# Values of odd heads copied by ScalarE, and the first two strips' convolution on TensorE

### What is the reference?

```python
x0 = depthwise_conv(x, kernel * mask) + x            # the layer that the change touches
y = layer_norm(x0, norm1); y = roll(y, (-3, -3))     # shifted windows of 7x7
q, k, v = split(windows(y) @ qkv_w.T)                # 8 heads of 16
a = softmax(q @ k.T * scale + bias[rel_index] + mask)
x1 = x0 + roll_back((a @ v) @ proj_w.T + proj_b)
out = x1 + gelu(layer_norm(x1, norm2) @ fc1_w.T + fc1_b) @ fc2_w.T + fc2_b
```

### What does the change do?

The odd heads' values are copied by ScalarE, directly behind the even ones, from the same bank and into the same place. For strips 0 and 1 the convolution is made on TensorE: a unit matrix is loaded, ScalarE scales it into eight diagonal matrices, one for each tap, nine matmuls with them sum up in a PSUM bank, and ScalarE copies the sum into `x0` in two pieces. VectorE begins with strip 2; the order of its first steps is written out, and from step 18 it is as before. The bias operations of VectorE stand at other places in its order. The loads of strip 1 and of the late weights change places.

```diff
@@ sync: loads
             sp.dma_start(columns_sb[:], columns).then_inc(columns_in, 16)
+            sp.dma_start(unit_sb[:], unit).then_inc(unit_in, 16)
             load_x(0)
             sp.dma_start(qkv_centre_sb[:], qkv_centre).then_inc(qkv_in, 16)
+            load_x(1)
             sp.dma_start(late_sb[:], late).then_inc(late_in, 16)
-            load_x(1)
@@ scalar
+            act.wait_ge(columns_in, 16)
+            act.wait_ge(unit_in, 16)
+            for i, (dy, dx) in enumerate(TAPS):
+                last = act.activation(tap_diag[:, i, :], unit_sb[:], ACT.Copy, scale=column("taps", 3 * dy + dx))
+            last.then_inc(diag_ready, 1)
...
+            def copy_first(n):
+                act.wait_ge(first_mm, n + 1)
+                summed = ps_all[:, FIRST_BANK[n], 0:TOK].rearrange("p (r c) -> p r c", c=SIDE)
+                rolled = strip_x0(n).rearrange("p (r c) -> p r c", c=SIDE)
+                act.activation(rolled[:, :, 0:SIDE - SHIFT], summed[:, :, SHIFT:SIDE], ACT.Copy)
+                act.activation(rolled[:, :, SIDE - SHIFT:SIDE], summed[:, :, 0:SHIFT], ACT.Copy).then_inc(first_conv, 1)
...
+            def copy_v_odd(n):
+                if n == 0:
+                    act.wait_ge(set_consts, 2)
+                act.activation(v[64:64 + N, n % VS, :, :].rearrange("p w (g e d) -> p (w g) e d", g=GROUPS, e=2)[:, :, 1, :],
+                               bank("product_v", n)[64:64 + N, :].rearrange("p (w d) -> p w d", d=HD), ACT.Copy)
...
                 on(copy_v_even, t - 15)
+                on(copy_v_odd, t - 15)
                 on(copy_k_odd, t - 15)
@@ vector
-            def copy_v_odd(n):
-                if n == 0:
-                    dve.wait_ge(set_consts, 2)
-                dve.wait_ge(v_mm, n + 1)
-                dve.tensor_copy(v[64:64 + N, n % VS, :, :].rearrange("p w (g e d) -> p (w g) e d", g=GROUPS, e=2)[:, :, 1, :],
-                                bank("product_v", n)[64:64 + N, :].rearrange("p (w d) -> p w d", d=HD)).then_inc(v_odd_ready, 1)
...
-                on(copy_v_odd, t - 16)
...
-            for t in range(STEPS):
+            tap_0(2)
...
+            tap_7(2)
...
+            tap_6(3)
+            normalise_1(0)
+            tap_7(3)
+            tap_0(4)
+            normalise_1(1)
+            tap_1(4)
+            add_table(0)
+            tap_2(4)
+            tap_0(5)
+            maxima_0(0)
+            tap_3(4)
+            normalise_1(2)
+            maxima_1(0)
+            tap_4(4)
+            sums_0(0)
+            tap_5(4)
+            tap_1(5)
+            for t in range(18, STEPS):
                 step(t)
@@ tensor
+            def first_tap(n, i):
+
+                dy, dx = (1, 1) if i < 0 else TAPS[i]
+                src = x_in[:, n, dy * WIDE:(dy + WS) * WIDE].rearrange("p (r c) -> p r c", c=WIDE)[:, :, dx:dx + SIDE]
+                return pe.matmul(ps_all[:, FIRST_BANK[n], 0:TOK].rearrange("p (r c) -> p r c", c=SIDE),
+                                 unit_sb[:] if i < 0 else tap_diag[:, i, :], src, start=i < 0, stop=i == len(TAPS) - 1)
...
+            first_tap(0, -1)
+            pe.wait_ge(diag_ready, 1)
+            first_tap(0, 0)
...
+            first_tap(0, 1)
+            first_tap(0, 2)
...
-            warm(4)
+            for i in range(3, len(TAPS)):
+                ins = first_tap(0, i)
+            ins.then_inc(first_mm, 1)
@@ tensor, centre_1, variance_1, spread_1 and product_v, each at strip 0
+                    pe.wait_ge(x_loaded[1], 16)
+                    for i in range(-1, 2):
+                        first_tap(1, i)
...
+                    first_tap(1, 2)
...
+                    first_tap(1, 3)
...
+                    for i in range(4, len(TAPS)):
+                        ins = first_tap(1, i)
+                    ins.then_inc(first_mm, 1)
...
+                    pe.wait_ge(first_conv, FIRST)
@@ tensor, transposes_0 and variance_2
-                after(pe, v_odd_ready, n + 2)
...
-                after(pe, v_odd_ready, n + 4)
```

More of the change, by code:

```diff
@@ L57 @@
 LATE = 7
+FIRST = 2
+FIRST_BANK = (4, 6)
 TAPS = [(dy, dx) for dy in range(3) for dx in range(3) if (dy, dx) != (1, 1)]
@@ L74, with build @@
 N_PAIRS = N_SCALARS + CPB_HID + REL * REL
-def build(nc, x, columns, pairs, qkv_centre, win_mask, late, rel_rows, rows_d, out):
+def build(nc, x, columns, pairs, qkv_centre, win_mask, late, unit, rel_rows, rows_d, out):
     with ExitStack() as ctx:
@@ L88, in build @@
         qkv_centre_sb = sb("qkv_centre_sb", [C, 3 * C + C])
+        unit_sb = sb("unit_sb", [C, C])
+        tap_diag = sb("tap_diag", [C, len(TAPS), C])
         late_sb = sb("late_sb", [C, C + 2 * HID + C])
@@ L222, in build @@
         conv_done = sem("conv_done")
+        unit_in = sem("unit_in")
+        diag_ready = sem("diag_ready")
+        first_mm = sem("first_mm")
+        first_conv = sem("first_conv")
         x0_hi = sem("x0_hi")
@@ L234, in build @@
         v_mm = sem("v_mm")
-        v_odd_ready = sem("v_odd_ready")
         q_mm = sem("q_mm")
@@ L363, in load @@
                     return
-                after(sp, conv_done, n - 4)
+                if n < IN + FIRST:
+                    sp.wait_ge(first_conv, n - IN + 1)
+                else:
+                    sp.wait_ge(conv_done, n - IN + 1 - FIRST)
                 load_x(n)
@@ L425, in low_1 @@
             def low_1(n):
-                pool.wait_ge(conv_done, min(n + 3, STRIPS))
+                pool.wait_ge(conv_done, min(n + 3, STRIPS) - FIRST)
                 pool.wait_ge(y_hi, n + 1)
@@ L503, in _ @@
             act.wait_ge(b_v_ready, 1)
-            def highx_1(n):
-                act.wait_ge(conv_done, n + 1)
+            def copy_first(n):
[4 more added lines that the diff above has]
+                act.activation(rolled[:, :, SIDE - SHIFT:SIDE], summed[:, :, 0:SHIFT], ACT.Copy).then_inc(first_conv, 1)
+            def highx_1(n):
+                if n < FIRST:
+                    copy_first(n)
+                    act.wait_ge(first_conv, n + 1)
+                else:
+                    act.wait_ge(conv_done, n + 1 - FIRST)
                 act.activation(x0_r[:, n % XRS, 0, :], strip_x0(n), ACT.Copy).then_inc(x0_hi, 1)
@@ L749, in tap_1 @@
             def tap_1(n):
-                dve.wait_ge(tap_done[0], n + 1)
+                dve.wait_ge(tap_done[0], n + 1 - FIRST)
                 tap(n, 1).then_inc(tap_done[1], 1)
             def tap_2(n):
-                if n == 1:
-                    late_biases()
-                dve.wait_ge(tap_done[1], n + 1)
+                dve.wait_ge(tap_done[1], n + 1 - FIRST)
                 tap(n, 2).then_inc(tap_done[2], 1)
             def tap_3(n):
-                dve.wait_ge(tap_done[2], n + 1)
+                dve.wait_ge(tap_done[2], n + 1 - FIRST)
                 tap(n, 3).then_inc(tap_done[3], 1)
             def tap_4(n):
-                dve.wait_ge(tap_done[3], n + 1)
+                dve.wait_ge(tap_done[3], n + 1 - FIRST)
                 tap(n, 4).then_inc(tap_done[4], 1)
             def tap_5(n):
-                dve.wait_ge(tap_done[4], n + 1)
+                dve.wait_ge(tap_done[4], n + 1 - FIRST)
                 tap(n, 5).then_inc(tap_done[5], 1)
             def tap_6(n):
-                if n == 0:
-                    attention_biases()
-                dve.wait_ge(tap_done[5], n + 1)
+                dve.wait_ge(tap_done[5], n + 1 - FIRST)
                 tap(n, 6).then_inc(tap_done[6], 1)
             def tap_7(n):
-                dve.wait_ge(tap_done[6], n + 1)
+                dve.wait_ge(tap_done[6], n + 1 - FIRST)
                 tap(n, 7).then_inc(conv_done, 1)
@@ L879, in _ @@
             dve.wait_ge(columns_in, 16)
-            for t in range(STEPS):
+            tap_0(2)
+            tap_1(2)
+            tap_2(2)
+            tap_3(2)
+            attention_biases()
+            tap_4(2)
+            tap_5(2)
+            tap_6(2)
+            tap_7(2)
+            tap_0(3)
+            tap_1(3)
+            tap_2(3)
+            tap_3(3)
+            late_biases()
+            tap_4(3)
+            tap_5(3)
+            tap_6(3)
[16 more added lines that the diff above has]
+            for t in range(18, STEPS):
                 step(t)
@@ L889, in warm @@
                     pe.matmul(to[:, 0:C], mean_w[:], mean_w[:], start=True, stop=True)
+            def first_tap(n, i):
[3 more added lines that the diff above has]
+                                 unit_sb[:] if i < 0 else tap_diag[:, i, :], src, start=i < 0, stop=i == len(TAPS) - 1)
             pe.wait_ge(set_consts, 1)
             warm(WARMERS)
+            pe.wait_ge(unit_in, 16)
+            pe.wait_ge(x_loaded[0], 16)
+            first_tap(0, -1)
+            pe.wait_ge(diag_ready, 1)
+            first_tap(0, 0)
             pe.wait_ge(pairs_in, 16)
@@ L1159, in _lay_out @@
         arr("L1_conv_cpb_w1").T, np.stack([np.repeat(steps, REL), np.tile(steps, REL)])], 1)
+    laid["unit"] = np.eye(C, dtype=np.float32)
```

### What did one profiled run look like?

One profiled execution on the slowest core, in us unless ns is written; L12 is line 12 of the kernel. 1 busy time (PEld: TensorE's weight loads), 2 busy tenths in 40 slices (PEclk: granted clock), 3 DMA queues, 4 the chain that ended last, 5 costly groups with the idle time before them and its releaser, 6 DMA issues.

```text
span 511.4 us, 18876 instructions; the slowest of 8 cores (508.3 to 511.4 us)
## 1 busy us (share of the span) xinstructions
PE 464.6 (91%) x8280; PEld 359.7 (70%) x8280; DVE 460.5 (90%) x779; ACT 434.5 (85%) x785; POOL 265.8 (52%) x208
## 2 busy tenths in 40 slices
PE   8675675799999999999999999999999999999997
PEld 7454554677777777777777777777777777777765
DVE  7899999899999999999999999999999999777521
ACT  4241566799999999899999999899999999998995
POOL 4236555645655566555555655666555556443420
PEclk8665799899999999999999999999999999999999
DMA  7210111012222222111122222222110111111111
GB/s 193 57 33 15 46 44 41 20 34 60 62 66 61 60 61 61 47 38 44 59 66 60 60 61 62 61 61 57 45 47 23 39 39 41 40 40 40 42 52 47
DMA packets 19087, 26.63 MB, mean 52 GB/s; under 512 B 6283, under 2 KB 10558, under 8 KB 19006
## 3 DMA queue, kind: packets, MB, share of 16 engines
q1 hardware_dynamic: 19006, 25.43, 17.6%
HBM read 18.40 MB, written 6.95 MB: 50 GB/s over the span
## 4 chain that ended last, share of the span: by engine, by line
DVE 68%; PE 23%; issue 4%; ACT 4%; DMA 0%; DVEq 0%
DVE acc L734 18%; DVE soft L803 10%; DVE den L815 5%; DVE den L819 5%; DVE x L739 5%; DVE neg_max L811 5%; DVE v L792 4%; PE ps_all L944 4%; DVE y L784 3%; DVE attn L833 3%; DVE neg_max L808 3%; DVE z L846 2%; PE ps_all L971 1%; DVE x L841 1%; DVE y_out L852 1%
## 5 line engine op out<-in xcount | busy, mean ns | idle before, releaser
L734 DVE SCALAR_TENSOR_TENSOR acc<-x_in,columns_sb,acc 128x392 f32<-128x392 f32 (+1 forms) x192 | 120.2, 652 | 0.3
L428 POOL TENSOR_TENSOR y_r<-y,y_r 128x392 fp32r<-128x392 f32 x32 | 33.4, 1045 | 107.1 <-DVE x L739 100.2
L944 PEld LDWEIGHTS ps_all<-late_sb,prob 113*128 113x128 f32 x512 | 58.1, 142 | 39.1 <-DVE soft L803 17.7
L944 PE MATMUL ps_all<-late_sb,prob 113*128 113x113 f32 x512 | 71.7, 265 | 12.2 <-DVE soft L803 11.8
L444 POOL TENSOR_TENSOR x_r<-x,x_r 128x392 fp32r<-128x392 f32 x32 | 41.2, 1287 | 63.0 <-ACT x_r L569 63.0
L438 POOL TENSOR_TENSOR soft<-soft,neg_max 128x784 f32<-128x784 f32 x32 | 57.3, 1791 | 23.9 <-DVE neg_max L811 23.5
L434 POOL TENSOR_TENSOR soft<-soft,neg_max 128x784 f32<-128x784 f32 x32 | 57.4, 1792 | 9.2 <-DVE neg_max L808 7.6
L803 DVE TENSOR_TENSOR soft<-ps_all,table 128x1568 f32<-128x1568 f32 x32 | 57.0, 1782 | 1.8 <-PE ps_all L934 1.7
L559 ACT ACTIVATE prob_t<-ps_all 128x784 f32<-128x784 f32 x32 | 26.4, 826 | 20.5 <-PE ps_all L944 20.5
L448 POOL TENSOR_TENSOR z_r<-z,z_r 128x392 fp32r<-128x392 f32 x32 | 32.7, 1020 | 17.6 <-ACT z_r L585 17.6
L615 ACT ACT_TABLE_LOAD x32 | 41.1, 1283 | 0.6
(11 more groups left out here) (164 smaller groups left out, 1328.7 us busy)
## 6 DMA issues: line engine op xcount, KB each, us to landing
inv_wide<-rows_d SPq DMA_DIRECT2D x32, 256.0 KB
x_in<-in_x SPq DMA_DIRECT2D x28, 261.0 KB, 4.3
out_y<-y_out SPq DMA_DIRECT2D x32, 196.0 KB, 3.8
x_in<-in_x SPq DMA_DIRECT2D x4, 319.0 KB, 4.7
late_sb<-in_late SPq DMA_DIRECT2D x1, 640.0 KB, 6.6
rows_d<-inv_across SPq DMA_DIRECT2D x32, 16.0 KB
qkv_centre_sb<-in_qkv_centre SPq DMA_DIRECT2D x1, 256.0 KB, 4.6
wmask<-in_win_mask SPq DMA_DIRECT2D x1, 196.0 KB, 8.2
```

What stands on the lines that cost most here:

```text
L734: return dve.scalar_tensor_tensor(out=sums, in0=src(dy, dx), scalar=scale, in1=sums, op0=ALU.mult, op1=ALU.add)
L944: ins = pe.transpose(to[:, p * 128:p * 128 + QUERIES], prob[0:QUERIES, n % PROBS, m:m + 2, :].rearrange("q e k -> q (e k)"), ident[0:QUERI ...
```

### How fast was the old version?

| | |
|---|---|
| time, median of 3 runs | 513.17 us (513.01 to 513.27) |
| the profiled execution's own time | 513.23 us |
| span of its slowest core, core 5 | 511.4 us (cores 508.3 to 511.4) |
| TensorE matmuls busy | 464.6 us (91%) |
| VectorE busy | 460.5 us (90%) |
| ScalarE busy | 434.5 us (85%) |
| GpSimd busy | 265.8 us (52%) |
| granted TensorE clock, 0 to 20, 20 to 40 and 40 to 60 us | 0.82, 0.67, 0.67 |
| VectorE taps 2 to 7 of a strip (L734) | 192 instructions, 120.2 us |
| full-precision matmuls of 128x128 by 128x392 on TensorE (L1030) | 64 instructions, mean 536 ns |
| chain that ended last | VectorE 68%, TensorE 23%, ScalarE 4% |

### What did the forecast say?

VectorE was taken to set the pace before, ScalarE after, with TensorE's chain limiting the gain in the start. From 513.2 us, 2 us for the ramp and 2.5 us for the start gave about 508.7 us, range 504 to 514.

### Did it help?

New time over old: 0.9935, so faster.

The kernel after takes 510.03 us (median), against 513.2 us for the kernel before measured beside it: a ratio of 0.9935, 95% interval 0.992 to 0.995. That is 3.2 us, inside the range of 504 to 514 us and 1.3 us above the point. The profiled execution took 510.19 us; its slowest core, core 0, spans 508.4 us. Executions in which the cores of one die were granted a lower clock (for the kernel after one of four, 529.18 us) count in the medians and not in the ratios; without it the kernel after stands at 509.87 us.

What follows compares the result with a forecast made beforehand.

Steps and rivals of the forecast that it cites:

- The pace passes from VectorE to ScalarE: Steady steps: VectorE falls to about 13.1 us per step, ScalarE rises from 13.2 to 13.7 and becomes the pacemaker.
- TensorE at 13.5 us right beside it: Steady steps: TensorE, at 13.5 us per step, was put close beside ScalarE's 13.7 us.
- About nothing over the steady steps: Steady steps: a step of 13.8 to 13.95 us was expected against 13.91 before, so about no gain.
- scores 3 us later, 2.5 us of gain: Start: TensorE's longer chain makes strip 0's scores 3 us later, leaving about 2.5 us of at most 5.4 us.
- The ramp, "about 2 us": Three or four ramp steps before ScalarE fills: VectorE's 0.6 us each come through, about 2 us gained.
- The way to the other side: Steps: serial value copies on ScalarE delay TensorE, 0.25 us per step, about 515 us; slower by over 0.2% given 0.16.

### Why was the prediction right, and where its sum was wrong?

Progress is told by the start of VectorE's add of the bias table to the scores of a strip ("the first table" is strip 0's), on the median of the eight cores. A tap is one of the eight VectorE passes that make a strip's convolution.

**The main cause.** The gain is the odd heads' copy, not the convolution. With the odd copy alone moved to ScalarE the kernel took 508.97 us, 4.3 us less than before; with the convolution alone on TensorE it took 512.71 us, 0.6 us less (ratio 0.9985, 0.9969 to 1.0). Both together, the change as it is, took 510.03 us. Before, VectorE was the fullest engine in the steady part (98.67 us of 100) and its 695 ns copy went to ScalarE, which had 4.8 us of 100 free and needed 593 ns for it.

**The number came out partly by luck.** The forecast of 508.7 us was put together from 2.5 us gained by the convolution in the start, 2 us by the odd copy in the ramp (the first few steps, in which ScalarE is not yet full; here strips 0 to 5) and nothing behind it. On the median core it was 1.6 us in the start, 0.4 in the ramp and 3.0 in the steady part, with 2.4 us lost again in the last four strips. The two terms left out nearly cancel, and the larger part of the gain was put to the part of the change that gives little.

**The pace passes from VectorE to ScalarE: right.** The prediction said that ScalarE would become the pacemaker at a step of 13.8 to 13.95 us, down from 13.91. After the change it is busy for 99.06 us of 100, the step is 13.82 us, and with the odd copy left out altogether the step fell by 0.63 us and the kernel took 492.42 us. The Trainium skill, in "Perfetto Trace Analysis", section "Identifying the Most-Contended Engine", takes the share of busy time as the measure of how near the limit VectorE and ScalarE are, and says that it is no good measure for TensorE. The traces agree: before, VectorE at 98.67 us of 100 held 68% of the chain that ended last, after, ScalarE at 99.06 holds 56%, and TensorE shows 97.98 us of 100 without being the limit.

**"TensorE at 13.5 us right beside it": wrong.** This step read TensorE's busy time (about 97 us of 100) as work. Without the odd copy TensorE did the same work in a step of 13.21 us, with a granted clock of 1.00 from 200 to 300 us in both kernels. At the longer step it showed 98 us of 100 busy, 13.6 us a step, so some 0.35 us of that can't have been needed work. How the records come to show it (modelled ends that reach over waits, for one) is not shown. The Trainium skill's section just named warns of the measure, for the reason that pipelined instructions look smaller in the trace; here the busy time was too large for a measure of work, not too small.

**"About nothing over the steady steps": right for an ordinary step, mis-sized for the stretch.** An ordinary step is 0.05 us shorter, 13.84 instead of 13.89 us. But the last strip of each image is convolved over nine rows instead of seven, so that VectorE's taps there are longer (0.73 us instead of 0.62), and two steps of 14.60 us became steps of 13.87; the steps beside them, 14.0 to 14.1 us before, are at 13.84 too. From strip 5 to strip 28 the lead grew from 2.0 to 5.0 us, half of it in those two steps, and the prediction had nothing of it.

**The end: not in the sum.** In the last four strips VectorE has no convolution left to do, and before the change the steps there fell to 12.7 to 12.9 us. With the odd copies on ScalarE the first of them stays at 13.8 and the next two are 13.4 us, and 2.4 of the 5.0 us are given back. With the odd copies of the last four strips back on VectorE the kernel took 507.72 us, some 2.2 us less than the change as it is, and the steps were back at 12.7 to 12.9 us.

**The start, "scores 3 us later, 2.5 us of gain": mechanism right, sizes off.** The scores of strip 0 start 3.55 us later on the slowest core and 3.9 us on the median one, and the first table is added 1.64 us earlier on the median core. The 10 us of taps that left VectorE came back as waits: 6.44 us ahead of the normalising of strip 1 and 3.95 us ahead of the first table, both for TensorE, besides 4.03 us at 8.85 us for the load of strip 2. The price of TensorE's part was too low: the prediction took 18 matmuls at 536 ns, 9.6 us, but that mean is of one record, and a full-precision matmul leaves two. The convolution of both strips left 36 matmul records and kept TensorE busy for 13.84 us of the first 32, with a granted clock of 0.95 there and not the 0.67 to 0.82 of before. Two runs show that TensorE's chain is what holds the start: with five taps of strip 1 left out the first table came 3.9 us earlier and the kernel took 506.36 us; without the matmuls on constants ahead of the first two value products it took 508.48 us.

**The ramp, "about 2 us": wrong for this change.** Between strips 0 and 5 the kernel after wins 0.4 us, where the odd copy alone wins 1.4. From strip 2 to strip 5 both win 1.1 to 1.3 us, but between strips 0 and 2 the lead of the kernel after shrinks by 0.8 us. One piece of it can be read: on the slowest cores the step from the first to the second table takes 12.89 us where the odd copy alone has 12.24, and in it a tap that is otherwise 0.62 us takes 1.27 us beside a GpSimd operation.

**The way to the other side** was that two serial copies on ScalarE delay keys and exponentials and TensorE waits, at 0.25 us a step. It did not come: the step became shorter.

**Still open:** whether the convolution on TensorE costs anything once the odd copy has moved. The change is about 1 us above the odd copy alone, and the median core's span 1.35 us above, but the intervals of the two ratios (0.992 to 0.995 and 0.9903 to 0.9934) overlap. That it gains nothing measurable there is shown; a loss is likely and not shown.

### What carries over to other kernels?

Cost an engine move in every stage by itself: the same copy was a small gain in the steady steps, a larger one at the strips with a longer convolution and a loss of 2.4 us in the last four, where the old owner had time to spare. Before work is taken from the engine that bounds the start, ask which chain comes next and how much sooner it could be done; here 10 us of taps taken away moved the first table by less than 2 us, and matmuls on constants, which before had some 5 us of slack behind them, stood on the path. A TensorE that showed 98 us busy of 100 still went through a step of 13.84 us in 13.21; only taking load from its neighbour told.

### What did the hardware show that was not expected?

**VectorE and GpSimd hold each other up.** The timeline of the kernel after, VectorE and GpSimd; the first number is the start, the second how long the group of x instructions took:

```profile
33.30 3.28 DVE L327 TENSOR_TENSOR table<-bias_q,wmask 128x392 f32<-128x392 f32 x4
...
42.07 1.01 POOL L434 TENSOR_TENSOR x_r<-x,x_r 128x392 fp32r<-128x392 f32 x1
42.24 1.27 DVE L769 SCALAR_TENSOR_TENSOR acc<-x_in,columns_sb,acc 128x392 f32<-128x392 f32 x1
```

The tap at 42.24 us takes 1.27 us beside a GpSimd operation that had started first and kept its 1.01 us, where the same tap alone takes 0.62; the four adds of the bias table at 33.30 us, with GpSimd idle, take 3.28 us. The same four in the kernel before, VectorE and GpSimd:

```profile
36.71 5.53 DVE L320 TENSOR_TENSOR table<-bias_q,wmask 128x392 f32<-128x392 f32 x4
...
36.87 1.53 POOL L428 TENSOR_TENSOR y_r<-y,y_r 128x392 fp32r<-128x392 f32 x1 [4.83 <-DVE x L739]
38.36 1.76 POOL L412 TENSOR_TENSOR wfc_r<-wfc,wfc_r 128x512 fp32r<-128x512 f32 x1
40.09 1.51 POOL L423 TENSOR_TENSOR x_r<-x,x_r 128x392 fp32r<-128x392 f32 x1
```

Beside three GpSimd operations they take 5.53 us, and GpSimd's of 128x392 take 1.53 and 1.51 us, where they take 1.01 alone. The Trainium skill, in "SBUF — State Buffer", section "SBUF: two separate sides", says that VectorE and GpSimd share a port pair under an exclusive lock, also when a VectorE instruction with two SBUF inputs meets a GpSimd one that reads SBUF. The traces agree with the direction: both have such inputs, the one that started first at 42.07 us was not held up, and the time of the wait shows as length of the instruction and not as idle time. No run here separates a lock from another way of sharing.

**TensorE's clock splits the cores of one run into two groups in the start.** In the kernel before three cores add the first table at 40.5 us, four at 42.2 to 42.3, and one at 41.5. The timeline of TensorE on core 1 and then on core 5 of the kernel before, the products of the start up to the constant matmuls:

```profile
9.68 0.89 PE L905 MATMUL ps_all<-gelu,qkv_centre_sb 128*128 128x384 f32 x2
10.41 0.76 PE L909 MATMUL ps_all<-columns_sb,soft 128*128 128x8 f32 x8
11.10 2.04 PE L889 MATMUL ps_all<-mean_w 128*128 128x128 f32 x8
```

```profile
10.26 1.63 PE L905 MATMUL ps_all<-gelu,qkv_centre_sb 128*128 128x384 f32 x2
11.68 1.24 PE L909 MATMUL ps_all<-columns_sb,soft 128*128 128x8 f32 x8
12.85 2.08 PE L889 MATMUL ps_all<-mean_w 128*128 128x128 f32 x8
```

TensorE's granted clock from 10 to 12 us is 0.79 on core 1 and 0.50 on core 5; it is 0.50 on all four late cores, 0.74 to 0.87 on the three early ones and 0.65 on the one between. So core 5 had already fallen to the 1.2 GHz level when it made the products of the query, key and value weights (1.63 us where core 1 took 0.89); both made the constant matmuls at about that level. Core 5 starts the group 1.75 us later, of which 0.58 us were there already at its first product, and VectorE waits for a bias product behind it, 2.37 us where it waits 0.93 on core 1. With the convolution's matmuls in this stretch TensorE is granted 1.00 up to 20 us, and the eight cores of the kernel after add the first table between 39.8 and 40.9 us.
